# Second attention: one tile of four searched among its exponentials, heads in pairs

**Profile.** One profiled execution on the slowest core, in us unless ns is written; L12 is line 12 of the kernel. 1 busy time (PEld: TensorE's weight loads), 2 busy tenths in 40 slices (PEclk: granted clock), 3 DMA queues, 4 the chain that ended last, 5 costly groups with the idle time before them and its releaser, 6 DMA issues. The chain is left out here.

```text
span 4146.5 us, 65887 instructions
## 1 busy us (share of the span) xinstructions
PE 2935.5 (71%) x17976; PEld 1941.2 (47%) x17976; DVE 3610.2 (87%) x14848; ACT 1875.5 (45%) x5687; POOL 1408.5 (34%) x2517
## 2 busy tenths in 40 slices
PE   0477777887777777777777777777777777765455
PEld 0344554555555544545555454555454555543222
DVE  7539999999999999999999999999999999999212
ACT  0235454554545454545555454545454554533100
POOL 0114343343434343434334343434343333433001
PEclk9877888888888888888888888888888888887667
DMA  6012222222222222222222222222222222222499
GB/s 197 26 37 79 89 68 87 82 78 76 87 71 84 87 76 82 81 81 73 84 77 82 83 85 73 81 90 69 86 78 83 79 84 71 87 80 88 133 375 317
DMA packets 362048, 396.55 MB, mean 96 GB/s; under 512 B 88851, under 2 KB 350518, under 8 KB 359734
## 3 DMA queue, kind: packets, MB, share of 16 engines
q1 hardware_dynamic: 357046, 387.78, 29.0%
q10 hardware_dynamic: 4608, 4.20, 0.3%
HBM read 202.62 MB, written 189.27 MB: 95 GB/s over the span
## 5 line engine op out<-in xcount | busy, mean ns | idle before, releaser
L1513 DVE MAX8 top<-work 128x8 f32<-128x256 f32 x3584 | 1330.3, 413 | 0.5
L1521 DVE MATCH_REPLACE8 work<-top,work 128x256 f32<-128x256 f32 x3072 | 1233.1, 409 | 0.0
L802 POOL TENSOR_SCALAR probs<-probs,rsum 128x256 f32<-128x256 f32 x512 | 238.0, 477 | 788.9 <-DVE rsum L1539 788.9
L790 POOL TENSOR_TENSOR scores<-scores,rel_in 128x512 f32<-128x512 f32 x256 | 322.6, 1281 | 509.6 <-ACT scores L1186 437.3
L1306 ACT ACTIVATE probs<-scores,nmax 128x256 f32<-128x256 f32 x512 | 231.7, 501 | 435.4 <-POOL nmax L770 435.2
L795 POOL TENSOR_SCALAR probs<-probs,rsum 128x128 f32<-128x128 f32 (+1 forms) x512 | 219.5, 446 | 483.1 <-DVE rsum L1448 483.1
L1186 ACT ACTIVATE probsT<-bank 128x384 f32<-128x384 f32 (+1 forms) x512 | 276.9, 545 | 220.4 <-PE bank L908 120.5
L1071 PE MATMUL bank<-xnT,wqk 128*128 128x256 f32 x1024 | 329.5, 479 | 48.9 <-ACT xnT L1186 48.9
L1116 PE MATMUL bank<-probsT,av 128*64 128x256 f32 x2048 | 296.9, 413 | 92.1 <-ACT av L1186 88.5
L1083 PE MATMUL bank<-ident,probs 128*128 128x128 f32 x1024 | 180.5, 305 | 208.5 <-issue 128.9
L1510 DVE MAX8 top<-scores 128x8 f32<-128x256 f32 x512 | 191.8, 416 | 126.9 <-issue 96.5
(11 more groups left out here) (205 smaller groups left out, 6594.9 us busy)
## 6 DMA issues: line engine op xcount, KB each, us to landing
rel_scr<-rel_sb SPq DMA_DIRECT2D x256, 383.0 KB, 2.5
rel_in<-rel_scr SPq DMA_DIRECT2D x256, 256.0 KB, 3.1
att_scr<-probs SPq DMA_DIRECT2D x256, 256.0 KB, 2.2
w_all<-in_w SPq DMA_DIRECT2D x32, 1024.0 KB, 14.2
w<-in_w SPq DMA_DIRECT2D x32, 1024.0 KB, 12.7
band<-att_scr SPq DMA_DIRECT2D x256, 127.0 KB, 2.4
img<-in_x SPq DMA_DIRECT2D x4, 1024.0 KB, 5.5
h_tok<-img SPq DMA_DIRECT2D x4, 1024.0 KB, 3.9
```

The lines of the kernel that those rows point to most:

```text
L790: pool.tensor_tensor(s, s, flat(rel_in[:, f % 2]), ALU.add).then_inc(s1_ready, 1)
L802: ins = pool.tensor_scalar(probs1[:, h % SLOTS, t, :], probs1[:, h % SLOTS, t, :], rsum1[:, h % 2, t:t + 1], 1.0, ALU.mult, ALU.mult)
L1513: last[t] = ch.step(dve.max(top[:, h % 2, t, r, :], src))
L1521: last[t] = ch.step(dve.match_replace(work[:, t, :], top[:, h % 2, t, r, :], src, NEG))
```

**Starting point.**

| what | value |
|---|---|
| median of 3 runs | 4146.31 us (4144.59 to 4146.74) |
| the profiled execution's own time, and its span | 4148.24 us, 4146.5 us |
| busy in the whole span: VectorE, TensorE, ScalarE, GpSimd | 3610.2, 2935.5, 1875.5, 1408.5 us |
| busy from 600 to 3400 us: VectorE, TensorE, ScalarE, GpSimd | 2679.29, 2130.45, 1445.81, 1084.47 us |
| reciprocals of row sums in that stretch (one per head) | 199 |
| idle time of VectorE before the first maxima in that stretch | 89.2 us |
| mean granted TensorE clock, as a share of full speed | 0.831 |

**Computes.**

```
scores = jnp.einsum('bhid,bhjd->bhij', q, k) * SCALE
...
scores = scores + jnp.einsum('bhid,ijd->bhij', q, rel_k)
top_vals = jax.lax.top_k(scores, TOPK)[0]          # TOPK = 64 of 256
threshold = top_vals[..., -1:]
scores = jnp.where(scores < threshold, -jnp.inf, scores)
attn = jax.nn.softmax(scores, axis=-1)
...
for i in range(ORDER):                             # 3 powers of attn times v
    a_v = jnp.einsum('bhij,bhjd->bhid', attn, v_curr)
```

**Patch.** Heads go in pairs, and the orders of the other engines' work are rearranged for that. Of the four tiles of a pair, three are searched as before. The fourth (tile 0 of the even head) is searched among its exponentials: after each list of eight, ScalarE takes the Sign of (eighth listed exponential - exponential), strictly scaled, which is +1 for what is below the list and -1 for what is listed, and adds the signs up; GpSimd multiplies exponentials and signs, so that what was listed turns negative; VectorE takes the next eight maxima of the product. The sums of signs tell how many were listed, so that GpSimd can void ranks behind the 64th, and a reduction on VectorE takes the limit. The core of the diff:

```diff
-            work = ssb("work", [P, NT, T])
+            work = ssb("work", [P, 2 * NT - 1, T])
...
 # GpSimd
+                    def keep_left(h, r):
+                        pool.wait_ge(side_ready, (ROUNDS - 1) * (h // 2) + r)
+                        pool.tensor_tensor(left[:, :], probs1[:, h % SLOTS, 0, :], side[:, :], ALU.mult)\
+                            .then_inc(left_ready, 1)
+                    def void_ranks(h):
+                        pool.wait_ge(side_ready, (ROUNDS - 1) * (h // 2 + 1))
...
+                        pool.tensor_tensor(void[:, :, :], rank2[:, :, :],
+                                           tally[:, :].unsqueeze(2).to_broadcast([P, ROUNDS, 8]), ALU.subtract)\
+                            .then_inc(void_steps, 1)
+                        pool.wait_ge(void_steps, h // 2 + 1)
+                        pool.tensor_scalar(void[:, :, :], void[:, :, :], 0.5, VOID, ALU.is_ge, ALU.mult)\
+                            .then_inc(void_ready, 1)
...
                         for p in range(4 * h, 4 * h + 4):
+                            q = p % 8
+                            if now is not None:
+                                if q < ROUNDS - 1:
+                                    keep_left(p // 8 * 2, q + 1)
+                                else:
+                                    void_ranks(p // 8 * 2)
...
-                            if h % 2 and p == 4 * h + 2:
-                                for j in n.makes(h):
-                                    rel_add(2 * j)
-                                    rel_add(2 * j + 1)
+                            for j in n.makes(h):
+                                if q in (6, 7):
+                                    rel_add(2 * j + q - 6)
...
                         if h % 2:
+                            if now is not None:
+                                scale(h - 1)
+                                scale(h)
+                                if h + 1 < H1:
+                                    negate(h + 1)
+                                    negate(h + 2)
                             for g in n.pairs(h):
                                 mix(g)
 # ScalarE
+                    def split(h, r):
+                        if r == 1:
+                            act.wait_ge(list0_ready, h // 2 + 1)
+                        else:
+                            act.wait_ge(list_ready, (ROUNDS - 1) * (h // 2) + r - 1)
+                        act.activation(side[:, :], probs1[:, h % SLOTS, 0, :], ACT.Sign, scale=STRICT,
+                                       bias=topE[:, r - 1, 7:8], accum_out=tally[:, r:r + 1]).then_inc(side_ready, 1)
...
+                    for h in range(0, H1, 2):
+                        p = 4 * h
                         if now is not None:
                             exp1(h)
+                        split_next(h, 1)
+                        point(p)
+                        for g in n.pairs(h):
+                            probs_leave(2 * g)
                         for j in n.makes(h):
+                            qk_out(j)
+                        if now is not None:
+                            exp1(h + 1)
+                        split_next(h, 2)
+                        point(p + 1)
+                        for j in n.makes(h):
+                            rel_leave(2 * j)
+                        for g in n.pairs(h):
+                            probs_leave(2 * g + 1)
+                        split_next(h, 3)
+                        point(p + 2)
+                        for j in n.makes(h):
+                            rel_leave(2 * j + 1)
+                        split_next(h, 4)
+                        for g in n.pairs(h):
+                            band_leave(g)
+                        point(p + 3)
+                        split_next(h, 5)
+                        for g in n.pairs(h):
+                            avT_leave(g, 0)
+                        point(p + 4)
+                        for j in n.makes(h):
+                            scores_leave(2 * j)
+                            scores_leave(2 * j + 1)
+                        split_next(h, 6)
+                        for g in n.pairs(h):
+                            av_leave(g, 0)
+                        point(p + 5)
+                        split_next(h, 7)
...
 # VectorE
+                    def thresholds(h):
+                        tiles = [(h, 1), (h + 1, 0), (h + 1, 1)]
...
+                        dve.max(top[:, 0, 0, 0, :], scores[:, h % SLOTS, 0, :]).then_inc(max1_ready, 1)
                         for r in range(ROUNDS):
+                            for i, (x, t) in enumerate(tiles):
...
+                                last[i] = ch.step(dve.max(top[:, x % 2, t, r, :], work[:, i, :]))
                             if r < ROUNDS - 1:
+                                for i, (x, t) in enumerate(tiles):
...
+                                    last[i] = ch.step(dve.match_replace(work[:, i, :], top[:, x % 2, t, r, :],
                                                                         src, NEG))
+                            if r:
+                                done = (ROUNDS - 1) * (h // 2) + r
+                                dve.wait_ge(left_ready, done)
+                                dve.max(topE[:, r, :], left[:, :]).then_inc(list_ready, 1)
+                            point(4 * h + r)
...
+                    def selects(h):
+                        dve.wait_ge(e1_ready, h + 2)
+                        ch.after(ch.n)
+                        dve.wait_ge(list_ready, (ROUNDS - 1) * (h // 2 + 1))
+                        dve.wait_ge(void_ready, h // 2 + 1)
+                        dve.tensor_tensor_reduce(flat(void), flat(topE), flat(void), 1.0, BIG, ALU.add, ALU.min,
+                                                 limit[:, :]).then_inc(limit_ready, 1)
+                        choose(h, 1)
+                        choose_in_exp(h)
+                        choose(h + 1, 0)
+                        invert_sums(h)
+                        choose(h + 1, 1).then_inc(p1_ready, 1)
+                        invert_sums(h + 1)
```

More of the change, by code:

```diff
@@ L61 @@
 BLOCKS = NH // QUARTERS
+STRICT = -(1.0 + 2.0 ** -22)
+VOID = 4.0
 class Chain:
@@ L567, in spills @@
             def spills(self, h):
-                return [h - 1] if self.x0 <= h - 1 <= self.x1 else []
+                return [x for x in (h - 2, h - 1) if self.x0 <= x <= self.x1]
             def pairs(self, h):
@@ L623, in build @@
             scores = ssb("scores", [P, SLOTS, NT, T])
-            work = ssb("work", [P, NT, T])
+            work = ssb("work", [P, 2 * NT - 1, T])
             top = ssb("top", [P, 2, NT, ROUNDS, 8])
             nmax1 = ssb("nmax1", [P, 2, NT])
+            side = ssb("side", [P, T])
+            left = ssb("left", [P, T])
+            topE = ssb("topE", [P, ROUNDS, 8])
+            tally = ssb("tally", [P, ROUNDS])
+            rank2 = ssb("rank2", [P, ROUNDS, 8])
+            void = ssb("void", [P, ROUNDS, 8])
+            limit = ssb("limit", [P, 1])
             lowT = ssb("lowT", [P, 2, P + MAXREL])
@@ L697, in turn @@
                     for h in range(H1):
-                        for x in n.spills(h):
-                            att_write(x)
-                        for j in n.makes(h):
[L701 to L705, removed]
+                        if h % 2 == 0:
+                            for x in n.spills(h):
+                                att_write(x)
+                            for x in n.spills(h):
+                                att_read(x)
                         for j in n.makes(h):
@@ L723, in turn @@
                     if now is not None:
-                        sp.wait_ge(att_back[(H1 - 2) % 2], 16 * n.x_like(H1 - 2))
+                        for x in (H1 - 4, H1 - 3):
+                            sp.wait_ge(att_back[x % 2], 16 * n.x_like(x))
                     sp.wait_ge(arrived, 4)
@@ L825, in turn @@
                         pool.memset(band[:, :, :, BAND:P], 0.0)
+                        pool.memset(tally[:, 0:1], 1.0 * T)
+                        for i in range(8):
+                            pool.memset(rank2[:, :, i:i + 1], 2.0 * (i + 1 - TOPK) + T)
                     if now is not None:
                         negate(0)
+                        negate(1)
                     for h in range(H1):
                         for p in range(4 * h, 4 * h + 4):
-                            if h % 2 == 0 and p == 4 * h + 1:
+                            q = p % 8
[4 more added lines that the diff above has]
+                                    void_ranks(p // 8 * 2)
+                            if q == 2:
                                 for g in n.pairs(h):
                                     low(g)
+                            if p == 4 and now is not None:
+                                if old is not None:
+                                    pool.wait_ge(av_ps, 1)
```

(97 more changed lines are left out.)

87 lines of the change are left out of this document (27 added, 60 removed).

**Estimate beforehand.** VectorE was taken to bound the attention turns: 335 us saved, less 180 to 245 us at pair ends and 130 to 190 us of ScalarE's lateness, tips slightly to slower: 4170 us predicted, range 4010 to 4300 us.

**After the run.** The changed kernel takes 4766.3 us (median of four runs, 4763.1 to 4768.7), against 4146.5 us in the runs of the kernel before beside it: a ratio of 1.150 (95% interval 1.148 to 1.152). The span of its profiled execution is 4761.4 us, 614.9 us more.

What follows compares the result with a forecast made beforehand.

Steps and rivals of the forecast that it cites:

- ScalarE's lateness: Attention rounds: ScalarE, in program order and waiting on TensorE between Signs, answers late by 1 to 1.5 us per pair, 130 to 190 us.
- the saving: VectorE's attention searches: seven of 28 replaces per pair go, net 2.6 us a pair, 335 us over 128 pairs if nothing waits.
- VectorE as the bound: Attention turns: VectorE's searches run back to back and set the time, 28.1 us per pair of heads.
- The reduction: Added on VectorE for the limit: about 0.3 us per pair by estimate; one select boundary less gives back about 0.2 us.
- The chain from VectorE through ScalarE and GpSimd and back: Fourth tile's lists: about 1.7 us with handovers, against 2.2 us of other searches in rounds 1 to 6, 1.0 in round 7.
- The wait at the end of each pair: Round 7 and void ranks behind GpSimd's addition: VectorE waits 1.4 to 1.9 us per pair, 180 to 245 us given back.
- The way to the other side: ScalarE's slots fit VectorE's rounds, idle time absorbs the Signs, only the pair-end wait remains: about 4010 us; chance of faster 0.43.

**Why the prediction was wrong.**

The main cause: in the changed kernel the search of one tile in four runs as a loop through VectorE, ScalarE and GpSimd, each of which takes its work in program order, and VectorE waited 809 us for it (648 us for products, 161 us for the ranks at the end of each pair), to save 215 us of its own busy time. With all the added work left on every engine, and the waits for Signs, products and void ranks taken away, the kernel took 4197.5 us in place of 4766.3: those waits are 569 of the 620 us lost. (VectorE still waits 41 us there for the exponentials of the first list. 569 is less than 809 because VectorE, freed of them, waits more elsewhere: its idle time fell by 475 us, and its busy time by 91 us, most of it in the reduction.)

The 569 us have two parts. With the waits inside the rounds taken away on both sides, but the wait at the end of a pair kept, the kernel took 4456 us: the loop in the rounds is 310 us, the tie at the end of a pair 258 us. (The last step also frees GpSimd from waiting for the Signs, and shortens VectorE's reduction by 77 us; these weren't taken apart.)

The forecast was a sum of three terms: 335 us saved if nothing waits, 180 to 245 us given back at the end of the pairs, and 130 to 190 us given back by ScalarE's lateness in the rounds. In the order in which the runs took things away, the same three terms measure 51 us lost in place of 335 saved, 258 us, and 310 us. So two steps failed, and the saving is the larger miss of the two.

Why so much is lost in the rounds: there VectorE and ScalarE meet seven times in every pair of heads, and whichever is late makes the other stand. VectorE stood 648 us for products, and ScalarE's Signs stood 385 us for VectorE's lists. ScalarE's stretches are uneven because its program between two Signs holds copies of TensorE's results, with a wait before each: ahead of the sixth Sign it copies an attention result and the scores, and VectorE waits 2.36 us per pair in that round alone, of 5.2 us in all seven. In one such round the list stood ready at 2012.91 us, and the Sign that needed it started at 2014.39, behind these copies. With the sixth and seventh Sign each moved ahead of copies, the wait of round 6 fell to 0.04 us, but three other rounds grew and the kernel gained only 91 us (4675 us). Taking away VectorE's half of the meeting alone gave 70 us (4697 us): the wait moved to the end of the pair, 161 to 585 us. Moving six Signs ahead lost 40 us (4806 us); there ScalarE stood 564 us for lists, and TensorE waited 266 us for a copy in place of 122 us. Whether some other order of ScalarE's program would do better was not tried. TensorE's wait for the copy that ScalarE makes of the attention's band (the tile bandT), 2.0 us before and 307 us after, is not a good witness for the loop: 131 us of it are there with the pairing alone, and 240 us in the kernel without the waits.

Point by point:

- VectorE as the bound, and the saving. This step failed. It was forecast that VectorE's searches bound the turns, that seven replaces per pair, 2.7 us, go, and that a short reduction of 0.3 us comes: net 335 us if nothing waits. Without the waits the kernel still lost 51 us. Three runs show why. The pairing of heads, which the sum put at nothing, took 4205 us alone, 60 us over the kernel before. The Signs, products and void operations put on ScalarE and GpSimd as idle work, beside a full search, made that 4317 us, another 112 us that the sum had at nothing. With VectorE's program then shortened it was 4197.5 us: VectorE did 316 us less, the kernel gained 119 us, and VectorE was idle 194 us longer, part of it before TensorE's results. So VectorE's work alone did not set the time of the turns.
- The reduction. The 0.3 us, and the 0.2 us for one select boundary less, rested on no row. In the changed kernel the reduction took 0.89 us on average, since in most pairs GpSimd's addition runs at the same moment; that is 76 of the 120 us by which the fall of VectorE's busy time, 215 us, misses the 335, and the rest was not taken apart.
- The chain from VectorE through ScalarE and GpSimd and back, priced at 1.7 us with handovers, was not priced too low: in one round of the trace it took 1.43 us from the Sign's start (2014.39 us) to that of the next maximum (2015.82).
- The wait at the end of each pair, forecast at 1.4 to 1.9 us. The wait in the changed kernel agrees: 0.44 us for the seventh product and 161.4 / 128 = 1.26 us for the ranks. Taken away, the tie was worth 258 us, a little over the 180 to 245.
- ScalarE's lateness, forecast at 1 to 1.5 us per pair, 130 to 190 us. This step failed too. In rounds 1 to 6 VectorE waited 4.8 us per pair (0.30, 1.37, 0.29, 0.46, 0.00 and 2.36), and the loop in the rounds was worth 310 us. The forecast named ScalarE's waits for TensorE between two Signs, but no number in it came from them, and it looked for the late Signs at the first layer's exponentials and at the Silu. The one that came latest stood behind the copies of two TensorE results in a row.
- The way to the other side, that ScalarE's idle time would absorb the Signs, only the wait at the end of each pair would remain, and the kernel fall to about 4010 us, was out of reach: even without any wait for Signs, products and void ranks the kernel did not come under the one before.

**What to carry to other kernels.**

Idle time of an engine is not by itself room for a chain that must answer within a fixed time: ScalarE was idle for more than half of the span before, but part of that idle time was waits for TensorE that stand in its program, and steps of the chain queued behind them. Before a serial step is sent through two in-order engines and back, take the longest stretch of their programs between two such steps, with the waits for third engines in it, and ask what those third engines wait for in turn. To size such a change, run it once with the new work in place and no engine waiting for it: here that took 4198 us against 4146 before, so the saving was gone before any of those waits. And the busy time taken off the busiest engine is not the time gained: here 316 us less of VectorE's work gave 119 us.

**What the runs showed of the hardware.**

The reduction of 128x64 elements on VectorE takes about 0.23 us alone and 1.25 us when it starts just after GpSimd's addition of 128x512. In the kernel with all the added work and no waits for it (4197.5 us), where it seldom meets that addition, its median is 226 ns; the group of that kernel:

```profile
L1631 DVE CUSTOM_DVE_ANT_0 spare<-topE,zeros 128x64 f32<-128x64 f32 x128 | 38.0, 297 | 14.9 <-DVE topE L1603 14.4
```

In the changed kernel its median is 1250 ns. At the end of one pair it starts at 2019.86, 0.09 us after GpSimd's addition, and ends at 2021.12, just behind the addition's end at 2021.04. Both operations stand right behind the void ranks, so they meet in most pairs. The changed kernel shows both durations itself: of the 125 reductions between 300 and 4400 us, 79 took over 1.2 us, and 15 that found GpSimd idle took 0.22 to 0.23 us. The Trainium skill, "GPSIMD Engine Reference", section "Specifications", says that GpSimd's access to SBUF is shared with VectorE and contends with VectorE instructions that have two SBUF inputs; these rows agree, since both inputs of the reduction, topE and void, lie in SBUF.

In the stretch shown here TensorE's clock was at its lower level after a long wait. In the changed kernel, from 2030 to 2040.5 us, before and after the band's copy (columns: span, busy us and count of PE, PEld, DVE, ACT and POOL, then the granted clock, DMA share and GB/s):

```profile
2030.00:2036.50 6.50, 0.26 (x3) 0.02 (x1) 5.30 (x23) 3.29 (x13) 2.27 (x4) 0.64 0.36 119
2036.50:2040.50 4.00, 3.90 (x26) 2.53 (x28) 2.94 (x10) 0.00 (x0) 3.57 (x8) 0.50 0.49 138
```

TensorE is idle for nearly all of the first 6.5 us, and then works at a granted clock of 0.50 of full speed, the lower of its two levels (1.2 of 2.4 GHz). In the 5 us before this stretch, 2025 to 2030 us, the granted clock was 1.00. The product of the band that follows this copy took 432 ns on average in the kernel before and 542 ns in the changed one, but the waits for the detour (Signs, products and void ranks) are not the cause of that: it took 475 ns with the pairing alone, 544 ns with the idle work beside a full search, and 540 ns in the kernel without those waits:

```profile
L1175 PE MATMUL bank<-bandT,rel_v 128*64 128x256 f32 x512 | 119.0, 540 | 0.0
```

Over the whole span the mean granted clock was 0.831 in the kernel before, 0.800 in the changed one and 0.846 without those waits, and TensorE's busy time 2935.5, 3092.3 and 2935.9 us. So with the waits TensorE's own work took 156 us longer; how much of that is in the 569 us was not measured apart.

The Signs needed no table load of their own: all table loads of the attention turns stand at the Silu and at the exponentials of the second attention, and none at the 896 Signs. The Trainium skill, "ScalarE: Activation LUTs", section "Table sets: the hidden batching unit", says that cheap functions, such as relu, copy, identity and abs, are in every set. In this trace Sign behaves like those functions. The loads at the Silu rose from 31 to 46, and those at the exponentials too, 1.28 us each; the pairing does that, since it has 46 and 46 without a Sign.
